# ScalarE's copy of the transposed probabilities, moved from behind the exponential of one slot to the front of the next

### What does this kernel compute?

```python
x = x + 0.5 * ffn(layernorm(x), ...)      # top-1 of 8 experts
# attention: per head, 4096 queries x 512 keys, head size 128
sim = einsum('hid,hjd->hij', qh, kh) * SCALE
mean = sim.mean(-1, keepdims=True)
attn = softmax((sim - mean) * 1.5 + mean)
x = x + einsum('bni,iq->bnq', einsum('hij,hjd->hid', attn, vh), Wout) + bout
x = x + 0.5 * ffn(layernorm(x), ...)
```

### What does the change do?

In ScalarE's slot function the block that copies the high plane is moved from behind the exponential to the front of it, and its unit goes from n-3 to n-4. The instruction and its waits are the same. The extra work at the end of the slot is not touched.

```diff
             def slot(n):
+                if unit(n - LAG_T - 1):
+                    u = n - LAG_T - 1
+                    act.wait_ge(pT_ps, u + 1)
+                    if u == 0:
+                        wait_rows(act, 0, SLOTS - 1)
+                    if u % G == 0 and u // G >= 2:
+                        act.wait_ge(av, G * (u // G) - G)
+                    act.activation(PTH[...], BK[2 + u % 2][...], ACT.Copy).then_inc(pT_hi, 1)
                 if unit(n):
                     ...
                     act.activation(PR[:, n % 4, :], score_bank(n)[:, :], ACT.Exp, ...).then_inc(probs, 1)
-                if unit(n - LAG_T):
-                    u = n - LAG_T
-                    act.wait_ge(pT_ps, u + 1)
-                    if u == 0:
-                        wait_rows(act, 0, SLOTS - 1)
-                    if u % G == 0 and u // G >= 2:
-                        act.wait_ge(av, G * (u // G) - G)
-                    act.activation(PTH[...], BK[2 + u % 2][...], ACT.Copy).then_inc(pT_hi, 1)
                 for i in range(G):
                     for g in ahead(n, 14 + i):
                         ln_norm(g, [i])
                 for g in ahead(n, 20):
                     ln_keep(g, turn_bank(g))
                 for g in after(n, 8, 1):
                     o_evac(g)
                 for g in after(n, 22, 1):
                     x2T_evac(g)
```

More of the change, by code:

```diff
@@ L861, in slot @@
             def slot(n):
+                if unit(n - LAG_T - 1):
[5 more added lines that the diff above has]
+                        act.wait_ge(av, G * (u // G) - G)
+                    act.activation(PTH[:, (u // G) % 2, :, (u % G) * P:(u % G + 1) * P],
+                                   BK[2 + u % 2][:, :].rearrange("p (c q) -> p c q", c=KC), ACT.Copy)\
+                        .then_inc(pT_hi, 1)
                 if unit(n):
@@ L869, in slot @@
                                    scale=MUN, accum_out=SU[:, n % 4:n % 4 + 1]).then_inc(probs, 1)
-                if unit(n - LAG_T):
-                    u = n - LAG_T
-                    act.wait_ge(pT_ps, u + 1)
-                    if u == 0:
-                        wait_rows(act, 0, SLOTS - 1)
-                    if u % G == 0 and u // G >= 2:
-                        act.wait_ge(av, G * (u // G) - G)
-                    act.activation(PTH[:, (u // G) % 2, :, (u % G) * P:(u % G + 1) * P],
-                                   BK[2 + u % 2][:, :].rearrange("p (c q) -> p c q", c=KC), ACT.Copy)\
-                        .then_inc(pT_hi, 1)
                 for i in range(G):
```

### What did one profiled run look like?

The page is one execution under the profiler, slowest core; times in us unless marked ns, Lnnn a source line. Parts: engine busy times, 40 slices in busy tenths (PEclk is TensorE's granted clock), DMA queues, the critical chain, the costliest instruction groups (busy, mean ns, idle before and its releaser), DMA issues.

```text
span 742.0 us, 15538 instructions
## 1 busy us (share of the span) xinstructions
PE 695.0 (94%) x4376; PEld 472.7 (64%) x4376; DVE 655.7 (88%) x1910; ACT 523.4 (71%) x1219; POOL 374.1 (50%) x507
## 2 busy tenths in 40 slices
PE   9988999989999999999999999999999998889992
PEld 7767888746556555655655655655565564669991
DVE  6989999998898999899899989899989987788882
ACT  4786777578778678778767867867876775546661
POOL 5066998344344345346346435534633633486662
PEclk9989999999999999999999999999999999999996
DMA  9951332210000000000000000000000011232210
GB/s 246 348 149 32 80 86 74 63 41 0 1 1 1 1 5 12 2 0 15 1 1 12 5 1 7 10 0 5 12 1 1 16 45 57 101 90 62 58 47 5
DMA packets 31794, 31.50 MB, mean 42 GB/s; under 512 B 5049, under 2 KB 26183, under 8 KB 31200
## 3 DMA queue, kind: packets, MB, share of 16 engines
q1 hardware_dynamic: 27360, 23.91, 11.0%
q0 software_dynamic: 3520, 6.40, 3.2%
q10 hardware_dynamic: 832, 0.21, 0.1%
HBM read 20.96 MB, written 10.47 MB: 42 GB/s over the span
## 4 chain that ended last, share of the span: by engine, by line
PE 47%; DVE 39%; issue 5%; POOL 2%; DMA 2%; ACT 1%; DVEq 1%; POOLq 0%; another core or an unknown queue 0%; SPq 0%; ACTq 0%
PE bank L1561 10%; DVE neg_max L1443 10%; PE bank L1563 9%; PE bank L1562 9%; DVE probsT_lo L1452 9%; PE bank L1785 9%; PE bank L1610 3%; DVE neg_max_unscaled L1446 3%; DVE hT_lo L1297 3%; PE bank L1596 2%; DVE slot_rows L1280 2%; DVE h L1276 2%; PE bank L1613 1%; DVE slot_rows L1289 1%; DMA rows<-in_L_attn_x 1%
## 5 line engine op out<-in xcount | busy, mean ns | idle before, releaser
L642 POOL TENSOR_SCALAR probs<-probs,row_inv 128x512 f32<-128x512 f32 x256 | 178.2, 697 | 266.1 <-DVE row_inv L1457 254.9
L868 ACT ACTIVATE probs<-bank,neg_max_unscaled,unscale_bits 128x512 f32<-128x512 f32 x256 | 199.2, 778 | 115.3 <-DVE neg_max_unscaled L1446 112.8
L1443 DVE TENSOR_REDUCE neg_max<-bank 128x1 f32<-128x512 f32 x256 | 175.9, 687 | 23.9 <-PE bank L1563 18.4
L1452 DVE TENSOR_TENSOR probsT_lo<-bank,probsT_hi 128x512 f16<-128x512 f32 x256 | 174.4, 681 | 3.3 <-ACT probsT_hi L877 3.2
L1785 PEld LDWEIGHTS bank<-ident,probs 128*128 128x128 f32 x1024 | 126.0, 141 | 65.9 <-issue 18.1
L1785 PE MATMUL bank<-ident,probs 128*128 128x128 f32 x1024 | 155.1, 274 | 8.6 <-DVE probsT_lo L1452 7.0
L877 ACT ACTIVATE probsT_hi<-bank 128x512 f16<-128x512 f32 x256 | 150.3, 587 | 3.2 <-PE bank L1785 3.2
L1561 PE MATMUL bank<-probsT_hi,vw_hi 128*128 128x512 f16 x256 | 98.1, 383 | 7.6 <-DVE probsT_lo L1452 6.7
L1562 PE MATMUL bank<-probsT_lo,vw_hi 128*128 128x512 f16 x256 | 97.5, 381 | 0.0
L1563 PE MATMUL bank<-probsT_hi,vw_lo 128*128 128x512 f16 x256 | 97.4, 380 | 0.0
L1561 PE MATMUL bank<-m_hi,xT_hi 128*128 128x512 f16 x256 | 97.0, 379 | 0.0
(11 more groups left out here) (239 smaller groups left out, 1189.9 us busy)
## 6 DMA issues: line engine op xcount, KB each, us to landing
b<-in_L_ffn_b SPq DMA_DIRECT2D x4, 1024.0 KB, 9.1
x_packed<-slot_rows SPq DMA_DIRECT2D x39, 65.5 KB
slot_rows<-slots SPq DMA_DIRECT2D x39, 65.5 KB
x_stats<-rows SPq DMA_DIRECT2D x4, 524.0 KB, 10.5
rows<-x_packed SPq DMA_DIRECT2D x8, 262.0 KB, 2.6
rows<-in_L_attn_x SPq DMA_DIRECT2D x4, 512.0 KB, 8.6
w_lo<-in_L_ffn_w SPq DMA_DIRECT2D x8, 256.0 KB, 6.6
w_hi_lo<-in_L_ffn_w SPq DMA_DIRECT2D x8, 256.0 KB, 8.6
```

Of the source, the lines that this page charges most:

```text
L642: pool.tensor_scalar(PR[:, u % 4, :], PR[:, u % 4, :], RI[:, u % 4:u % 4 + 1], 2.0 ** P_BITS, ALU.mult, ALU.mult).then_inc(normed, 1)
L868: act.activation(PR[:, n % 4, :], score_bank(n)[:, :], ACT.Exp, bias=NMS[:, n % 4:n % 4 + 1], scale=MUN, accum_out=SU[:, n % 4:n % 4 + 1]) ...
L1443: v.tensor_reduce(NM[:, n % 4:n % 4 + 1], score_bank(n)[:, :], AX.X, ALU.max, negate=True)\
L1452: v.tensor_tensor(PTL[at], BK[2 + u % 2][:, :].rearrange("p (c q) -> p c q", c=KC), PTH[at], ALU.subtract).then_inc(pT_lo, 1)
```

### How long did it take before?

| | |
|---|---|
| time, median of 3 runs | 744.14 us (742.95 to 746.9) |
| the profiled execution | 743.87 us, span 742.0 us |
| granted TensorE clock | 0.985 |
| busy: PE, DVE, ACT, POOL | 695.0, 655.7, 523.4, 374.1 us |
| exponential (L868), 256 times | 778 ns each |
| copy of the high plane (L877), 256 times | 587 ns each |
| low plane (L1452), 256 times | 681 ns each |

### Faster or slower?

The edit cost 0.94% of the run time.

The changed kernel takes 750.4 us (median of ten runs, 747.69 to 754.0) against 743.25 us for the kernel before on the same chip (ten runs, the three of the table above among them): a ratio of 1.0094, 95% interval 1.0067 to 1.0122. By that ratio it is slower by 7.0 us, between 5.0 and 9.1. The profiled executions have spans of 749.4 and 742.0 us, at granted clocks of 0.982 and 0.985. From 150 to 620 us, inside the attention, the granted clock is 1.00 in both traces, so the clock is not what separates them there.

The account below looks back on a forecast made before the run. TensorE was taken to set the attention's pace, VectorE directly on its heels. Delays of about 0.8 us per group, taken as 0.7 over seven groups, add 5 us to 744.5: 749.0 us forecast, between 745.0 and 751.5.

Parts of the forecast that it names:

- ScalarE's sequence is unchanged but for the extra work: ScalarE in attention: exponential and copy keep their order; only some slots' extra work moves, from behind the copy to before it.
- The output evacuation makes a low plane late by 0.35 to 0.4 us: ScalarE's output eviction takes the copy's place, so VectorE's low plane starts 0.35 to 0.4 us late per group.
- The first normalised row costs 0.3 to 0.35 us, the next three nothing: First row on ScalarE moves VectorE's low plane by 0.3 to 0.35 us; the next three find VectorE already shifted.
- The x2T evacuation costs 0.15 to 0.2 us, the xT evacuation nothing: x2T on ScalarE moves a low plane by 0.15 to 0.2 us; xT falls where VectorE waits for TensorE, costing nothing.
- The delays reach TensorE, which cannot catch up: VectorE has no idle time behind the late low planes, so delays reach TensorE's products with V; no size of its own.
- The sum: Attention total: about 0.8 us per group, seven groups, 5.5 us; taken as 0.7 per group, 5 us.
- The forecast's own three delays: Low planes late per group: output eviction 0.35 to 0.4 us, first row 0.3 to 0.35, x2T eviction 0.15 to 0.2.
- the discount: Attention groups: 0.8 us per group lowered to 0.7, as some delay would land in waits that exist.

### Why was the prediction right?

The cause. Moving the copy from behind the exponential of one slot to the front of the next leaves ScalarE's sequence as it was wherever a slot holds nothing else: exponential, copy, exponential. What changes place is the extra work at the end of seven slots of each group of 32. It (a normalised row tile, or the evacuation of a PSUM bank) stood behind the copy and in front of the next exponential, and it now stands in front of the copy. The next exponential starts no later for that; the copy does. VectorE's subtraction for the low plane (the low fp16 part of the transposed probabilities) then starts up to 0.37 us later. The exponentials there start mostly 1.73 us apart, and VectorE's instructions follow each other without a gap, so the delay reaches TensorE's product of the probabilities with the folded values, VW, and most of it stays in the time: 0.86 us per group of 32 units (a unit is one tile of rows and one head, worked on in one slot), 7 us in all, 743.25 to 750.4 us.

Point by point.

- *ScalarE's sequence is unchanged but for the extra work.* Right. The copy's idle time was 3.2 us in the page before and is 3.3 us after. With the copy in front in all 256 slots and only one of the three parts of the extra work in front of it (the output evacuation, the rows, or the evacuations of xT and x2T) the kernel took 746.7 to 747.4 us beside 745.55 for the kernel before, and inside the attention its trace fell behind that of before only where that extra work stands (the first group's slot 14 aside): the copy's new place costs nothing by itself.
- *The output evacuation makes a low plane late by 0.35 to 0.4 us.* Right: 0.35 us in six groups of the changed kernel, 0.34 with it alone in front of the copy. In the last group it was 0.47.
- *The first normalised row costs 0.3 to 0.35 us, the next three nothing.* Right for the first row and as a sum, 0.34 us; wrong for the next three. They bring the delay to 0.48 us, and 0.14 of it is gone one slot on, because a wait of VectorE for TensorE shrinks from 0.56 to 0.42 us.
- *The x2T evacuation costs 0.15 to 0.2 us, the xT evacuation nothing.* Right for x2T, 0.17 us. The xT evacuation cost nothing in six groups and 0.27 us in the first, where VectorE has no wait for TensorE at that place.
- *The delays reach TensorE, which cannot catch up.* Right but for 0.14 us per group. Each reappears as a wait in front of a product with VW (0.22, 0.18 and 0.28 us in one group). VectorE still waits for TensorE three times in the latter half of the group, 0.42, 0.56 and 0.85 us where it was 0.56, 0.56 and 0.85. Those waits end when TensorE delivers, and TensorE is itself late; the first of them took up the 0.14 us by which VectorE was later than TensorE. With the output evacuation three slots later, where VectorE has 1.2 us of its own work, 0.35 us per group went away in six groups, and the kernel took 749.18 us beside 745.55 for the kernel before in the same comparison.
- *The sum.* The forecast was 749.0 us, 5 us over the time of before as known then; measured were 7.0. It took 0.8 us per group, brought down to 0.7 on the thought that some would fall into waits that exist, times seven. This is the term that was mis-sized. The forecast's own three delays add up to between 0.8 and 0.95 us, so 0.8 was already their low end, and a group costs 0.86 us. The thought behind the discount was right in kind: 0.14 us did fall into a wait. But the later rows, put at nothing, brought the same 0.14 us. The part groups at both ends came to 1.16 and 0.75 us. 0.5 us of the 1.16 is one short VectorE instruction; without it about 6.5 of the 7.1 us are left that the two traces differ by in the attention. The range of 745.0 to 751.5 us held the result.

A late item delays what stands behind it because ScalarE keeps to its list. In the changed kernel, with the evacuation listed first, at 463.78, the copy started at 464.44, although the exponential before it had left room at 463.78; in the kernel before, with the copy listed first, it took that place at once, at 458.82, and the evacuation came behind it. The Trainium skill, page "TensorE: Matmul & The Clock Gate", section "Step-by-step: what each phase is for", says that TensorE is the only engine that reorders, and that only by pulling weight loads ahead. By that rule ScalarE cannot slip a ready copy past an evacuation, and these two places of the traces agree.

What stays open: the long VectorE instruction at slot 14 of the first group stands in three of the five traces of kernels with the copy in front (the changed kernel, rows alone in front, xT and x2T alone in front) and not in the one trace of the kernel before. One trace each does not show whether the order has a part in it.

### What carries over to other kernels?

When an instruction moves across a slot boundary of a software pipeline, write out the engine's flat sequence before and after: the neighbour it was meant to pass may not change at all, and the occasional work at the boundary does. Then ask of each such piece whether its new successor is waited for at once; rare work belongs behind the result that the pacing engines want next, or in a slot where they are held up anyway. Don't discount a delay for the idle time of an engine that only waits for the same late path: of 2.0 us that VectorE waited for TensorE in the latter half of a group, only 0.14 took anything back. And price each piece of a row of small ones by itself: the three rows put at nothing brought 0.14 us.

### What did the runs show of the hardware?

A VectorE instruction on 128x4 elements (L1238, the shift of the layer norm) took 0.16 us in the six later groups where it occurs, in all six kernels. In the first group it took 0.16 us in three traces and 0.67 us in the other three, and the next exponential moved with it by 0.5 us. The instructions around it were the same on VectorE and TensorE in all six kernels, so the duration is not a property of the instruction alone. Just before the attention it took 0.58 to 0.60 us in five of the six traces; in the sixth it began 0.09 us before GpSimd's instruction there (L593) and took 0.14. Each time it was long, it ended within 0.02 us of the end of a GpSimd instruction that had started before it. With only the rows in front of the copy it ran from 165.88 to 166.55, and GpSimd's normalisation like this:

```profile
165.86 0.68 POOL L642 TENSOR_SCALAR probs<-probs,row_inv 128x512 f32<-128x512 f32 x1
```

That looks as if it was held up until GpSimd had finished. But in the first group's three short cases the same GpSimd instruction had also started 0.02 to 0.03 us before it, so what decides between the two is not shown.
